# A graph network's message pass: another order on TensorE and VectorE, and one more chunk of rows multiplied on ScalarE

## The chip, the cores and the metric

One core of a Trainium2 chip runs the whole program. The metric is the device time of one execution in microseconds (us). TensorE, VectorE, ScalarE, GpSimd and SyncE each take their instructions in order from their own queue; they are tied together by semaphores that the kernel sets and waits for by hand.

## The reference

There are 12,500 nodes with 128 features and 412,500 edges sorted by destination, each with 32 features. The first layer is a message network, the second layer two graph convolutions with batch norms; each is followed by a layer norm.

```python
row, col = (edge_index[0], edge_index[1])
msg_in = jnp.concatenate([x[row], edge_attr], axis=-1)
h = msg_in @ W1 + b1
h = jax.nn.gelu(_layernorm(h, g1, be1), approximate=False)
msg = h @ W2 + b2
agg = jax.ops.segment_sum(msg, col, num_segments=x.shape[0])
u = jnp.concatenate([x, agg], axis=-1) @ Wu + bu
...
src, dst, norm = _gcn_norm(edge_index, N)
for W, b, g, be in ((W0, b0, g0, be0), (W1, b1, g1, be1)):
    h = _gcn_conv(h, src, dst, norm, W, b, N)   # segment_sum((h @ W)[src] * norm, dst)
    h = jax.nn.relu(_batchnorm(h, g, be))
```

The change is in the edge part of the first layer, up to `agg`.

## The kernel before, in words

`prepare` and `node_table` make a table in DRAM with one row for each node (its part of `msg_in @ W1`, and what the variance needs). `edge_codes` turns sources and destinations into codes. `message_pass` goes over all edges; it takes about the first six tenths of the time. Then `node_update`, twice `conv_table`, `conv_pass`, `leftover` and `batch_norm`, and `last_norm`; the diff leaves all of them as they are.

`message_pass` works in steps. A step `s` is one group of 1024 edges: 8 tiles (`TG`) of 128 edges in 4 chunks (`NC_CH`) of 2 tiles (`CHUNK`). There are 404 steps. Buffers turn in a ring of four (`RING`), `k` being the step's place in it. Each engine has its own loop over the steps, in which it does pieces of several steps, one behind the other:

- SyncE loads the indices and the edge features of step `s`. GpSimd gathers the table's rows, one indirect DMA for each tile (L545). It begins the first four tiles when two chunks of the step four before are scaled, and the others when all four are (semaphore `scaled`).
- TensorE, `edge_part` (L562): the edge features times weights into PSUM `msg_ps_e`, which holds two chunks. VectorE, `join` (L638), adds them to the gathered rows. A chunk's edge matmul waits until the chunk two before is joined.
- VectorE makes the variance (`var_products`, `var_dot`, `var_row`, `var_eps`, L644 to L656) and, for two steps at once, by Newton's method the inverse root `msg_rstd` (L686, spread over the even steps).
- Two steps later the rows are normalised into `msg_hid`. For the first `DVE_CH` chunks VectorE multiplies and adds in one instruction for each tile (`scale`, L701). For the others ScalarE multiplies tile by tile (`multiply`, L834), and VectorE adds the shift by chunks (`shift`, L711), having waited for ScalarE (semaphore `multiplied`). Both count up `scaled`, in the order of the chunks. ScalarE then runs the Gelu on each chunk (`gelu`, L843), behind the load that is named below.
- VectorE, `place` (L692), makes a one-hot matrix of the destinations in a window of 64 nodes. TensorE, `segment_sum` (L574), multiplies it with the Gelu's result, chunk by chunk, into `msg_ps_sum`: chunks 0 and 1 in the step behind the Gelu's, 2 and 3 in the one after that. VectorE, `add` (L453), adds the sum to the window (`msg_window`), which ScalarE's queue has loaded from the accumulator in DRAM (`load`, L447) and stores back (`store`, L440). A load waits, in ScalarE's queue, until the store before it has landed.
- Beside this, the pass prepares counts for the two convolutions. VectorE makes marks (`mark_rows` L723 in the steps k=0 and k=2, `mark_codes` L736 at the end of each step: six, six, six and four code marks for k = 0 to 3). In the following step TensorE makes from them nine products (six where k=0) of two matmuls each (`count`, L590) into two PSUM buffers, and ScalarE evicts each (`evict`, L854). A product waits until the eviction two before is done.

Nothing plans the order: it is written by hand, in `step` of TensorE, in `even_step` and `odd_step` of VectorE and in `step` of ScalarE. The loops of TensorE and VectorE have four steps in their body, those of SyncE and ScalarE eight (`double_ring_steps`). In ScalarE's order the multiplication stands behind the second eviction in odd steps, and behind the last in even steps.

Of the kernel before, what the change touches and what calls it, by code (L numbers as in the profile page):

```python
# [36 lines left out]
RING = 4  # L37
CHUNK = 2
NC_CH = TG // CHUNK
DVE_CH = NC_CH // 2  # L40
D = 128
ED = 32
H = 256
# [417 lines left out]
def message_pass(nc, sh, a, m):  # L461

    with ExitStack() as ctx:
# [86 lines left out]
        @block.tensor  # L550
        def _(pe):
            def edge_part(s, i, k, chunks):


                pe.wait_ge(edges_in[k], i * 48 + 48)
                for c in chunks:

                    wait_for(pe, joined, s * NC_CH + (c - 1))
                    for j in range(CHUNK):
                        t = c * CHUNK + j  # L560
                        r = slice(t % QK * ED, (t % QK + 1) * ED)
                        last = nc.tensor.matmul(ps_e[:, c % 2, j, 0:TV], ea_t[r, k, t // QK, :], m["wm"][r, :],  # L562
                                                start=True, stop=True)
                    last.then_inc(ea_done, 1)

            def segment_sum(s, k, chunks):

                if chunks[0] == 0:
                    pe.wait_ge(placed, s + 1)
                    wait_for(pe, added, s - 1)  # L570
                for c in chunks:
                    pe.wait_ge(activated, s * NC_CH + (c + 1))
                    for t in range(c * CHUNK, (c + 1) * CHUNK):
                        ins = nc.tensor.matmul(ps_sum[k % 2], onehot[:, k, t, :], hid[:, k, t, :],  # L574
                                               start=(t == 0), stop=(t == TG - 1))
                if chunks[-1] == NC_CH - 1:
                    ins.then_inc(summed, 1)

            def count(i, k, first, last):

                for n in range(PAIRS_OF[k][0] * 3 + first, min(PAIRS_OF[k][0] * 3 + last, PAIRS_OF[k][-1] * 3 + 3)):
                    p, c = divmod(n, 3)
                    if c == 0:
                        pe.wait_ge(marked, i * CT + (2 * p + 2))
                    if n == 0:
                        wait_for(pe, evicted, i * (3 * SUB))
                    elif n >= 2:
                        pe.wait_ge(evicted, i * (3 * SUB) + (n - 1))
                    for j in range(2):
                        ins = nc.tensor.matmul(ps_count[:, n % 2, 0:MW], row_marks[:, 2 * p + j, :],  # L590
                                               code_marks[:, p - PAIRS_OF[k][0], j, c * MW:(c + 1) * MW],
                                               start=(j == 0), stop=(j == 1))
                    ins.then_inc(counted, 1)

            def step(s, i, k):
                def count_part(first, last):
                    if k >= 1:
                        count(i, k - 1, first, last)
                    elif not isinstance(s, int):
                        count(i - 1, RING - 1, first, last)  # L600

                edge_part(s, i, k, (0, 1))
                count_part(0, 2)
                if not isinstance(s, int):
                    segment_sum(s - 4, k, (2, ))
                count_part(2, 4)
                if not isinstance(s, int):
                    segment_sum(s - 4, k, (3, ))
                count_part(4, 5)
                edge_part(s, i, k, (2, 3))  # L610
                count_part(5, 7)
                if not isinstance(s, int) or s >= 3:
                    segment_sum(s - 3, (k - 3) % RING, (0, ))
                count_part(7, 8)
                if not isinstance(s, int) or s >= 3:
                    segment_sum(s - 3, (k - 3) % RING, (1, ))
                count_part(8, 9)

            pe.sem_inc(summed, RING)
            ring_steps(pe, sh.G, step)  # L620
            count(sh.CN - 1, RING - 1, 0, 9)
            segment_sum(sh.G - 4, 0, (2, 3))
            for g in (sh.G - 3, sh.G - 2, sh.G - 1):
                segment_sum(g, g % RING, range(NC_CH))

        @block.vector
        def _(dve):
# [112 lines left out]
            def even_step(s, i, k):  # L740
                pair = i * 2 + k // 2 - 1
                join(s, i, k, 0)
                root_shift(pair)
                join(s, i, k, 1)
                root_guess(pair)
                if not isinstance(s, int):
                    add(dve, s - 4, k)
                root_square(pair, 0)
                place(s - 2, (k - 2) % RING)
                root_times(pair, 0)  # L750
                join(s, i, k, 2)
                root_step(pair, 0)
                join(s, i, k, 3)
                root_square(pair, 1)
                var_products(s, i, k)
                root_times(pair, 1)
                var_dot(s)
                root_step(pair, 1)
                var_row(s, k)
                root_square(pair, 2)  # L760
                var_eps(s, k)
                root_times(pair, 2)
                root_step(pair, 2)
                for t in range(DVE_CH * CHUNK):
                    scale(s - 2, (k - 2) % RING, pair, t)
                for c in range(DVE_CH, NC_CH):
                    shift(s - 2, (k - 2) % RING, c)
                mark_rows(i, k)
                mark_codes(i, k)

            def odd_step(s, i, k):
                pair = i * 2 + k // 2 - 1
                kl = (k - 2) % RING
                join(s, i, k, 0)
                scale(s - 2, kl, pair, 0)
                join(s, i, k, 1)
                scale(s - 2, kl, pair, 1)
                if not isinstance(s, int):
                    add(dve, s - 4, k)
                place(s - 2, (k - 2) % RING)  # L780
                scale(s - 2, kl, pair, 2)
                join(s, i, k, 2)
                scale(s - 2, kl, pair, 3)
                join(s, i, k, 3)
                var_products(s, i, k)
                shift(s - 2, kl, 2)
                var_dot(s)
                shift(s - 2, kl, 3)
                var_row(s, k)
                var_eps(s, k)  # L790
# [37 lines left out]
        def _(act):  # L828
# [29 lines left out]
            def step(s, i, k, h, at):  # L858
                pair = i * 2 + k // 2 - 1
# [4 lines left out]
                    elif not isinstance(s, int):  # L864
                        evict(i - 1, RING - 1, 1 - h, at if h else at - 1, first, last)

                evict_part(0, 2)
                if k % 2 and (not isinstance(s, int) or s >= 2):
                    multiply(s - 2, (k - 2) % RING, pair)
                evict_part(2, 5)  # L870
                if not isinstance(s, int):
                    store(act, s - 4, k)
                evict_part(5, 9)
                if k % 2 == 0 and (not isinstance(s, int) or s >= 2):
                    multiply(s - 2, (k - 2) % RING, pair)
                if not isinstance(s, int) or s >= 3:
# [1052 lines left out]
```

## Time and profile before

| | |
|---|---|
| median of 3 runs | 9806.88 us (9797.01 to 9808.05) |
| the profiled execution | 9805.07 us, span 9803.3 us |
| busy, share of the span | PE 77%, DVE 58%, POOL 56%, ACT 35% |
| mean granted TensorE clock | 0.892 of full speed |
| moved by DMA | 1939.60 MB, mean 198 GB/s |

The span in 40 slices; a digit is the busy share in tenths. The message pass is the long even stretch, from the second slice to the 24th:

```profile
PE   4777777777777777777777774999999579999982
DVE  5888888888888888888888866111111131111114
ACT  2555555555555555555555534000000020000002
POOL 0655555555555555555555521766666247666650
PEclk8888888888888888888888887999999789999995
```

PE is TensorE's matmuls, PEld its weight loads, DVE VectorE, ACT ScalarE, POOL GpSimd; a q behind a name means the engine's queue, which issues DMAs. L701 is line 701 of the kernel. In a timeline each row has its start and duration in us, the instruction, how many of its kind follow each other, and in brackets the idle time of the engine before it, with what ended it ("issue": nothing that the profile shows).

### The profile page before, as it was taken

How to read it: one execution, taken by the hardware profiler on the slowest of the kernel's cores; microseconds unless marked ns; L12 is line 12 of the kernel's file. 1: busy time of each engine (PE TensorE's matmuls, PEld its weight loads, DVE VectorE, ACT ScalarE, POOL GpSimd, SP SyncE). 2: the span in 40 equal slices, each digit the busy share in tenths (PEclk: the TensorE clock that was granted, in tenths of full speed). 3: DMA queues.
4: the chain of work that ended last, by engine and by line, in shares of the span. 5: the costliest groups of instructions: out<-in, count | busy, mean ns of one | idle time of the engine just before them, and what ended most of it. 6: DMA issues, size and time to landing. Idle time of an engine off the chain costs nothing. (4 is left out here: it accounts for less than half of the span.)

```text
span 9803.3 us, 178473 instructions
## 1 busy us (share of the span) xinstructions
PE 7510.0 (77%) x42663; PEld 3458.9 (35%) x42663; DVE 5688.4 (58%) x15055; ACT 3402.2 (35%) x7109; POOL 5499.4 (56%) x5563
## 2 busy tenths in 40 slices
PE   4777777777777777777777774999999579999982
PEld 3222222222222222222222253444444244444441
DVE  5888888888888888888888866111111131111114
ACT  2555555555555555555555534000000020000002
POOL 0655555555555555555555521766666247666650
PEclk8888888888888888888888887999999789999995
DMA  5555555555555556555655554877777568777883
GB/s 196 182 185 178 184 179 181 181 181 182 178 185 177 186 175 187 175 188 175 187 175 188 175 166 162 256 249 247 245 244 244 135 215 257 250 248 248 252 218 100
DMA packets 1011073, 1939.60 MB, mean 198 GB/s; under 512 B 242422, under 2 KB 843759, under 8 KB 996592
## 3 DMA queue, kind: packets, MB, share of 16 engines
q1 hardware_dynamic: 621334, 1090.82, 33.0%
q0 software_dynamic: 266496, 757.95, 28.0%
q10 hardware_dynamic: 122560, 83.43, 2.9%
q8 instruction: 221, 3.62, 0.2%
q14 instruction: 462, 3.78, 0.1%
HBM read 1535.57 MB, written 396.02 MB: 197 GB/s over the span
## 5 line engine op out<-in xcount | busy, mean ns | idle before, releaser
L545 POOL DMA_INDIRECT msg_rows<-table,msg_idx x3232 | 3279.2, 1015 | 2216.7 <-DVE msg_hid L711 913.7
L1071 PE MATMUL conv_ps_dense<-conv_adj,split 128*128 128x484 bf16 x14112 | 3028.0, 374 | 180.4 <-DMA conv_adj<-counts 85.9
L1036 POOL DMA_INDIRECT conv_rows<-conv_table,conv_idx x2304 | 2201.7, 956 | 1569.9 <-issue 739.9
L590 PE MATMUL msg_ps_count<-msg_code_marks,msg_row_marks 128*128 128x363 bf16 x6666 | 1667.4, 365 | 1518.4 <-DVE msg_code_marks L736 1371.4
L854 ACT ACTIVATE msg_counts<-msg_ps_count 128x363 bf16<-128x363 f32 x3333 | 1596.8, 504 | 1900.3 <-PE msg_ps_count L590 1774.7
L574 PE MATMUL msg_ps_sum<-msg_hid,msg_onehot 128*64 128x257 f32 x6464 | 1976.9, 437 | 14.4 <-ACT msg_hid L843 14.4
L1071 PEld LDWEIGHTS conv_ps_dense<-conv_adj,split 128*128 128x128 bf16 x14112 | 1352.4, 97 | 1729.2 <-issue 179.1
L1094 DVE TENSOR_TENSOR cols<-cols,conv_ps_dense 128x11 f32 x2112 | 353.2, 167 | 1940.4 <-DVE cols L1094 1294.3
L590 PEld LDWEIGHTS msg_ps_count<-msg_code_marks,msg_row_marks 128*128 128x128 bf16 x6666 | 504.7, 106 | 2732.7 <-issue 1820.4
L1670 ACT ACTIVATE cols<-cols,colc 128x896 f32<-128x896 f32 x28 | 29.1, 1041 | 3551.4 <-DVE cols L1677 3551.2
L638 DVE TENSOR_TENSOR msg_rows<-msg_rows,msg_ps_e 128x576 f32<-128x576 f32 x1616 | 1204.7, 746 | 40.8 <-PE msg_ps_e L562 25.7
L574 PEld LDWEIGHTS msg_ps_sum<-msg_hid,msg_onehot 128*64 128x64 f32 x6464 | 856.3, 153 | 931.8 <-issue 663.0
L843 ACT ACTIVATE msg_hid<-msg_hid 128x512 f32<-128x512 f32 x1616 | 883.8, 618 | 282.2 <-DVE msg_hid L711 210.4
L736 DVE TENSOR_SCALAR msg_code_marks<-ramp,code 128x1089 bf16<-128x1089 f16 x2222 | 968.9, 506 | 8.6
L834 ACT ACTIVATE msg_hid<-msg_rows,msg_rstd 128x256 f32<-128x256 f32 x1616 | 682.8, 496 | 229.9 <-DVE msg_rstd L686 213.0
L701 DVE SCALAR_TENSOR_TENSOR msg_hid<-msg_rows,msg_rstd,msg_ps_const 128x256 f32<-128x256 f32 x1616 | 717.6, 476 | 7.1
L562 PE MATMUL msg_ps_e<-wm,msg_ea_t 32*128 32x288 f32 x6464 | 627.3, 455 | 55.9 <-DMA msg_ea_n<-in_ea_n 47.0
L453 DVE TENSOR_TENSOR msg_window<-msg_window,msg_ps_sum 64x257 f32<-64x257 f32 x404 | 170.3, 421 | 853.5 <-PE msg_ps_sum L574 838.1
L711 DVE TENSOR_TENSOR msg_hid<-msg_hid,msg_ps_const 128x512 f32<-128x512 f32 x808 | 539.7, 679 | 1.1 <-ACT msg_hid L834 0.4
L1094 DVE TENSOR_TENSOR cols<-cols,conv_ps_near 128x64 f32 x288 | 63.9, 222 | 778.7 <-PE conv_ps_near L1058 638.6
L562 PEld LDWEIGHTS msg_ps_e<-wm,msg_ea_t 32*128 32x128 f32 x6464 | 255.7, 184 | 312.0 <-issue 260.3
L723 DVE TENSOR_TENSOR msg_row_marks<-msg_ps_const,row_of 128x1536 bf16<-128x1536 f32 x202 | 326.8, 1618 | 0.0
(212 smaller groups left out, 3408.8 us busy)
## 6 DMA issues: line engine op xcount, KB each, us to landing
conv_adj<-counts SPq DMA_DIRECT2D x1344, 423.5 KB
counts<-msg_counts SPq DMA_DIRECT2D x101, 2964.5 KB, 9.7
msg_ea_t<-in_ea_t SPq DMA_DIRECT2D x404, 128.0 KB
msg_ea_n<-in_ea_n SPq DMA_DIRECT2D x404, 128.0 KB
msg_rows<-table,msg_idx POOLq DMA_INDIRECT x3232, 3.0
conv_rows<-conv_table,conv_idx POOLq DMA_INDIRECT x2304
msg_window<-acc ACTq DMA_DIRECT2D x404, 64.2 KB
acc<-msg_window ACTq DMA_DIRECT2D x404, 64.2 KB
```

Source lines behind the costliest of these rows:

```text
L545: nc.gpsimd.indirect_dma_start(rows[:, k, t, :], None, m["table"], bass.IndirectOffsetOnAxis(idx[:, k * TG + t:k * TG + t + 1], axis=0)).t ...
L562: last = nc.tensor.matmul(ps_e[:, c % 2, j, 0:TV], ea_t[r, k, t // QK, :], m["wm"][r, :], start=True, stop=True)
L574: ins = nc.tensor.matmul(ps_sum[k % 2], onehot[:, k, t, :], hid[:, k, t, :], start=(t == 0), stop=(t == TG - 1))
L590: ins = nc.tensor.matmul(ps_count[:, n % 2, 0:MW], row_marks[:, 2 * p + j, :], code_marks[:, p - PAIRS_OF[k][0], j, c * MW:(c + 1) * MW], ...
L638: nc.vector.tensor_tensor(r, r, ps_e[:, c % 2, :, 0:TV], ALU.add).then_inc(joined, 1)
L701: ins = nc.vector.scalar_tensor_tensor(out=hid[:, k, t, 0:H], in0=rows[:, k, t, 0:H], scalar=rstd[:, k % 2, t:t + 1], in1=be1, op0=ALU.mul ...
L736: nc.vector.tensor_scalar(code_marks[:, n, j, :], m["ramp"][:, :], m["code"][:, bass.ds(i * CT + (2 * p + j), 1)], None, ALU.is_equal).the ...
L834: ins = nc.scalar.activation(hid[:, k, t, 0:H], rows[:, k, t, 0:H], ACT.Identity, scale=rstd[:, k % 2, t:t + 1])
L843: nc.scalar.activation(h, h, ACT.Gelu).then_inc(activated, 1)
L854: nc.scalar.activation(counts[:, h, c * BANK_B:(c + 1) * BANK_B, p * SLOTS:(p + 1) * SLOTS], ps_count[:, n % 2, 0:MW].rearrange("p (b s) - ...
L1036: nc.gpsimd.indirect_dma_start(rows[:, r, t, :], None, m["conv_table"][layer], bass.IndirectOffsetOnAxis(idx[:, r * TG + t:r * TG + t + 1] ...
L1071: last = nc.tensor.matmul(ps_dense[k][:, 0:dense], m["split"][:, c * CH_B + b, q * D:(q + 1) * D], adj[:, n % A_RING, :, :, b * SW:(b + 1) ...
```

## The change

`DVE_CH` goes from 2 to 1. So in `scale` VectorE has tiles 0 and 1 instead of 0 to 3, in `shift` the chunks 1, 2 and 3 instead of 2 and 3, and ScalarE multiplies the tiles 2 to 7 instead of 4 to 7.

The order in the three `step` functions is also changed. TensorE does the segment sums of chunks 2 and 3 together ahead of all counts; the edge matmuls of chunks 2 and 3 come behind the third count instead of the fifth; the segment sum of chunk 0 comes behind the fifth count and that of chunk 1 behind the seventh. VectorE does `add` behind `var_products` (odd steps) or behind the second Newton round's product (even steps). ScalarE splits its evictions 3, 3, 3 instead of 2, 3, 4 around the multiplication of odd steps and the store.

```diff
--- before.py
+++ after.py
@@ -37,7 +37,7 @@
 RING = 4
 CHUNK = 2
 NC_CH = TG // CHUNK
-DVE_CH = NC_CH // 2
+DVE_CH = 1
 D = 128
 ED = 32
 H = 256
@@ -600,21 +600,17 @@
                         count(i - 1, RING - 1, first, last)
 
                 edge_part(s, i, k, (0, 1))
-                count_part(0, 2)
                 if not isinstance(s, int):
-                    segment_sum(s - 4, k, (2, ))
-                count_part(2, 4)
-                if not isinstance(s, int):
-                    segment_sum(s - 4, k, (3, ))
-                count_part(4, 5)
+                    segment_sum(s - 4, k, (2, 3))
+                count_part(0, 3)
                 edge_part(s, i, k, (2, 3))
+                count_part(3, 5)
+                if not isinstance(s, int) or s >= 3:
+                    segment_sum(s - 3, (k - 3) % RING, (0, ))
                 count_part(5, 7)
                 if not isinstance(s, int) or s >= 3:
-                    segment_sum(s - 3, (k - 3) % RING, (0, ))
-                count_part(7, 8)
-                if not isinstance(s, int) or s >= 3:
                     segment_sum(s - 3, (k - 3) % RING, (1, ))
-                count_part(8, 9)
+                count_part(7, 9)
 
             pe.sem_inc(summed, RING)
             ring_steps(pe, sh.G, step)
@@ -743,8 +739,6 @@
                 root_shift(pair)
                 join(s, i, k, 1)
                 root_guess(pair)
-                if not isinstance(s, int):
-                    add(dve, s - 4, k)
                 root_square(pair, 0)
                 place(s - 2, (k - 2) % RING)
                 root_times(pair, 0)
@@ -754,6 +748,8 @@
                 root_square(pair, 1)
                 var_products(s, i, k)
                 root_times(pair, 1)
+                if not isinstance(s, int):
+                    add(dve, s - 4, k)
                 var_dot(s)
                 root_step(pair, 1)
                 var_row(s, k)
@@ -775,16 +771,15 @@
                 scale(s - 2, kl, pair, 0)
                 join(s, i, k, 1)
                 scale(s - 2, kl, pair, 1)
+                place(s - 2, (k - 2) % RING)
+                join(s, i, k, 2)
+                shift(s - 2, kl, 1)
+                join(s, i, k, 3)
+                var_products(s, i, k)
                 if not isinstance(s, int):
                     add(dve, s - 4, k)
-                place(s - 2, (k - 2) % RING)
-                scale(s - 2, kl, pair, 2)
-                join(s, i, k, 2)
-                scale(s - 2, kl, pair, 3)
-                join(s, i, k, 3)
-                var_products(s, i, k)
+                var_dot(s)
                 shift(s - 2, kl, 2)
-                var_dot(s)
                 shift(s - 2, kl, 3)
                 var_row(s, k)
                 var_eps(s, k)
@@ -864,13 +859,13 @@
                     elif not isinstance(s, int):
                         evict(i - 1, RING - 1, 1 - h, at if h else at - 1, first, last)
 
-                evict_part(0, 2)
+                evict_part(0, 3)
                 if k % 2 and (not isinstance(s, int) or s >= 2):
                     multiply(s - 2, (k - 2) % RING, pair)
-                evict_part(2, 5)
+                evict_part(3, 6)
                 if not isinstance(s, int):
                     store(act, s - 4, k)
-                evict_part(5, 9)
+                evict_part(6, 9)
                 if k % 2 == 0 and (not isinstance(s, int) or s >= 2):
                     multiply(s - 2, (k - 2) % RING, pair)
                 if not isinstance(s, int) or s >= 3:
```

## Rows read from the trace of the kernel before

**Rows 1.** Busy time by engine, nine double turns; then granted clock, DMA share, GB/s

```profile
2581.41:3564.24 982.83, 712.02 (x3492) 287.42 (x3492) 815.70 (x2016) 553.84 (x1170) 584.71 (x576) 0.87 0.59 181
```

**Rows 2.** Timeline of VectorE: start, duration, instruction, idle before; first and last add

```profile
2581.41 0.41 DVE L453 TENSOR_TENSOR msg_window<-msg_window,msg_ps_sum 64x257 f32<-64x257 f32 x1 [3.20 <-PE msg_ps_sum L574]
...
3564.24 0.41 DVE L453 TENSOR_TENSOR msg_window<-msg_window,msg_ps_sum 64x257 f32<-64x257 f32 x1 [2.98 <-PE msg_ps_sum L574]
```

**Rows 3.** Waits, 2500 to 4500: us in total, times, longest

```profile
ACT msg_counts L854 <- PE msg_ps_count L590: 643.4, 723, 2.0
...
PE msg_ps_count L590 <- DVE msg_code_marks L736: 496.2, 146, 6.0
...
DVE msg_window L453 <- PE msg_ps_sum L574: 302.1, 146, 3.2
```

**Rows 4.** Timeline of VectorE, steps k=1 and k=2 of one turn

```profile
3030.25 0.75 DVE L638 TENSOR_TENSOR msg_rows<-msg_rows,msg_ps_e 128x576 f32<-128x576 f32 x1
...
3034.34 0.43 DVE L453 TENSOR_TENSOR msg_window<-msg_window,msg_ps_sum 64x257 f32<-64x257 f32 x1 [1.89 <-PE msg_ps_sum L574]
...
3042.54 0.74 DVE L638 TENSOR_TENSOR msg_rows<-msg_rows,msg_ps_e 128x576 f32<-128x576 f32 x1
...
3045.10 0.42 DVE L453 TENSOR_TENSOR msg_window<-msg_window,msg_ps_sum 64x257 f32<-64x257 f32 x1 [0.82 <-PE msg_ps_sum L574]
...
3049.34 0.17 DVE L686 SCALAR_TENSOR_TENSOR msg_rstd<-msg_work,msg_root 128x16 f32<-128x16 f32 x1
...
3051.12 1.38 DVE L711 TENSOR_TENSOR msg_hid<-msg_hid,msg_ps_const 128x512 f32<-128x512 f32 x2
...
3053.82 2.72 DVE L736 TENSOR_SCALAR msg_code_marks<-ramp,code 128x1089 bf16<-128x1089 f16 x6
...
3056.46 0.74 DVE L638 TENSOR_TENSOR msg_rows<-msg_rows,msg_ps_e 128x576 f32<-128x576 f32 x1
```

**Rows 5.** Groups by line and shape, 1000 to 5000: busy us, mean ns, idle before

```profile
L701 DVE SCALAR_TENSOR_TENSOR msg_hid<-msg_rows,msg_rstd,msg_ps_const 128x256 f32<-128x256 f32 x1174 | 521.5, 476 | 5.2
...
L834 ACT ACTIVATE msg_hid<-msg_rows,msg_rstd 128x256 f32<-128x256 f32 x1176 | 496.8, 496 | 155.6 <-DVE msg_rstd L686 155.6
...
L711 DVE TENSOR_TENSOR msg_hid<-msg_hid,msg_ps_const 128x512 f32<-128x512 f32 x586 | 391.5, 679 | 0.3
```

**Rows 6.** Timeline of TensorE, step k=1 and the start of k=3

```profile
3034.54 0.77 PE L562 MATMUL msg_ps_e<-wm,msg_ea_t 32*128 32x288 f32 x8
...
3037.39 1.08 PE L574 MATMUL msg_ps_sum<-msg_hid,msg_onehot 128*64 128x257 f32 x4
...
3055.01 1.40 PE L590 MATMUL msg_ps_count<-msg_code_marks,msg_row_marks 128*128 128x363 bf16 x4 [4.65 <-DVE msg_code_marks L736]
```

**Rows 7.** Timeline of ScalarE, steps k=1 and k=2

```profile
3029.64 1.11 ACT L854 ACTIVATE msg_counts<-msg_ps_count 128x363 bf16<-128x363 f32 x2 [1.77 <-PE msg_ps_count L590]
...
3030.64 1.68 ACT L834 ACTIVATE msg_hid<-msg_rows,msg_rstd 128x256 f32<-128x256 f32 x4
...
3035.56 0.52 ACTq L440 DMA_DIRECT2D acc<-msg_window  x1
...
3039.83 0.51 ACTq L447 DMA_DIRECT2D msg_window<-acc  x1
...
3040.45 2.19 ACT L843 ACTIVATE msg_hid<-msg_hid 128x512 f32<-128x512 f32 x4 [1.02 <-DVE msg_hid L711]
...
3050.09 0.89 ACT L834 ACTIVATE msg_hid<-msg_rows,msg_rstd 128x256 f32<-128x256 f32 x2
```

**Rows 8.** Timeline of ScalarE where its loop of eight steps begins anew

```profile
3015.74 0.89 ACT L854 ACTIVATE msg_counts<-msg_ps_count 128x363 bf16<-128x363 f32 x2 [1.32 <-issue]
...
3018.20 0.89 ACT L854 ACTIVATE msg_counts<-msg_ps_count 128x363 bf16<-128x363 f32 x2 [1.57 <-issue]
```

**Rows 9.** DMA issues, 2500 to 4500: KB each, us to landing

```profile
msg_rows<-table,msg_idx POOLq DMA_INDIRECT x1172, 3.0
```

**Rows 10.** Two microseconds after TensorE went idle; the last columns begin with the clock

```profile
3052.00:3054.00 2.00, 0.00 (x0) 0.00 (x0) 2.00 (x3) 1.99 (x4) 1.68 (x2) 0.81 0.34 80
```

## The prediction

> **What bounds the kernel now.** I read the stage table first. Nine double turns of the message pass (72 steps, from the accumulation that ends one window to the same one nine double turns later) take 982.83 us [rows 1, 2], so eight steps take 109.2 us and one 13.65. In that stretch VectorE is busy 815.70 us (83%), TensorE 712.02, GpSimd 584.71 and ScalarE 553.84, at a granted clock of 0.87 [rows 1]. No engine is full. The message pass has 404 steps, 50.5 times eight: about 5515 us of the whole; nothing else is touched by the diff.
>
> The waits say who holds whom [rows 3]: VectorE's `add` waited 302.1 us in 2000 for `msg_ps_sum`, 146 times, about 2.07 us in every step. TensorE's `count` waited 496.2 us for VectorE's code marks. ScalarE's evictions waited 643.4 us for counts, as their partner. It is a ring: VectorE makes marks at the end of a step; TensorE can't start its counts before them, and since two counts and a mark wait stand ahead of the segment sums in its order, the sum that `add` needs comes late; VectorE stands until then.
>
> The timeline gives the length of each step. With time 0 at the first join of a step, the odd step k=1 goes from 3030.25 to 3042.54 and the even step k=2 from there to 3056.46 [rows 4]: 12.29 and 13.92 us.
>
> **The change, part by part.** Durations are those of the profiled execution, 9805.07 us (span 9803.3), 1.8 us under the median of the runs shown, 9806.88; I add my difference to it.
>
> 1) `segment_sum(s - 4, k, (2, 3))` goes ahead of all counts in TensorE's order, and `add` goes several instructions later in VectorE's. Both chunks were given to Gelu two steps earlier, so TensorE can do the edge matmuls (0.77) and two segment chunks (about 2 x 1.0, [rows 6]) in the time in which it waits for marks today (4.65 us, [rows 6]). VectorE's wait of 2.07 a step is then gone. Taken alone: 404 x 2.07 = 836 us. That is not what I forecast, since something else is late next.
>
> 2) VectorE's work. It drops two scale instructions (476 ns each) and gains one shift on 512 columns (679 ns) [rows 5]. In a run of equal instructions they follow each other faster: two shifts take 1.38 [rows 4], so one is about 0.6 to 0.68. Saved: about 0.2 to 0.3 us a step. Small.
>
> 3) ScalarE's work. It gains two multiplications in each step, 496 ns each [rows 5], and 0.39 apart inside a run of four (1.69 for four, less 0.50, over 3 [rows 7]). So +0.8 us per step; six take 2.5 us. ScalarE's queue is in order and its other work has not moved away: in each step nine evictions (two in 0.89 [rows 8]), the store and the load, which each hold the queue for about 1.0 us (0.62 from the load's issue to the first Gelu [rows 7], and by an estimate 0.4 ahead of it for reading the window's address), and four Gelus in 2.19 [rows 7]. I count per four steps 33 evictions x 0.48 (between alone and in a run), 24 multiplications x 0.42, 16 Gelus x 0.55 and four stores and loads x 2.05: 43 us, 10.7 a step. VectorE needs (815.70 / 72 - 0.2) = 11.1. The two are nearly equal, and they are chained, so the sum of waits decides. I walk the chain in time.
>
> *Odd step k=1, 0 at its start.* ScalarE's first two evictions run from -0.6 to +0.5 and the multiplication starts at +0.39 today [rows 4, 7]. Now a third eviction stands ahead: its count must wait for the first eviction, so it ends about 1.3; six multiplications end at 3.75. Meanwhile TensorE did the edges of chunks 2 and 3 behind joins 0 and 1 (ready 1.8), so VectorE's join 2 isn't held. Evictions 3 to 5 end near 5.85, the last held by a segment chunk ahead of its count. VectorE's `add` ends 5.65 (five joins and products of 0.4 to 0.75, shift 1, two scales, the one-hot). Store until 6.9; evictions 6 to 8, in lockstep with a segment chunk and three counts, end near 8.4; load, Gelu: end 11.7. One thing more: the load waits until the store has landed. Store and load stand 4.27 us apart today [rows 7], and the load follows the eviction ahead of it at once, so landing takes under 4.27; after the change they stand about 2.6 apart. The nearest row with a landing time is the gathers' 3.0 us [rows 9]. Bounds of what the load's wait costs: 0 and 1.7; by the nearest row 0.4, which I take. Gelu ends near 12.1. VectorE's own odd step is 10.2: 12.29 less the wait of 1.89 [rows 4] and less 0.2. So the odd step gives back 2.1 us, and ScalarE runs 1.9 us into the next one, where today it is 0.1 (3040.45 + 2.19 against 3042.54 [rows 4, 7]).
>
> The Trainium skill, "DMA: Bandwidth & Descriptors", section "Anatomy of one DMA", gives a transfer a fixed part of about 2.0 us and bytes over 436 GB/s, mostly the receipt of the write, and warns that a write to HBM can delay the semaphore surprisingly long. For the store's 64.2 KB that is an estimate of 2.15 us, by which the load never waits and the 0.4 falls away (about 80 us over the kernel); the warning speaks for the other end. No row here shows which.
>
> *Even step k=2, 0 at its start.* First evictions 1.9 to 2.8. The third count comes behind the first eviction, at 2.5, and the edges of chunks 2 and 3 now stand behind it: chunk 2 is there at 3.35, whereas VectorE reaches join 2 at 2.3. So VectorE stands 1.1 us: in place of the 0.82 for which the add waited there [rows 4]. Then lockstep of counts, evictions, two segment chunks and store: from the end of Gelu to the multiplication I get 7.1 us; today it is 7.5 (3050.09 less 3042.6 [rows 7]). The multiplication starts at 9.0. Newton's result is ready at 7.2 (today 3049.51, that is 6.97, less 0.82 and with 1.1 [rows 4]), so ScalarE is 1.8 late. Six multiplications end 11.5, and VectorE, which has only one chunk of its own to scale, must wait for each: its last shift ends 12.2 (today 9.96, [rows 4]). Row marks and code marks follow, 3.96 us as today (3052.50 to 3056.46 [rows 4]). Length 16.2, against 13.92. The pair k=1, k=2: 26.4 against 26.21. No gain: what the odd step saves, the even one pays.
>
> *k=3 and k=0.* k=3 has four code marks instead of six, about 0.85 less (six in 2.64, up to the next step's join [rows 4]): 9.35. Gelu then runs 2.85 into k=0. There are six evictions instead of nine and one segment chunk less in front of the multiplication, which starts at 8.4; last shift 11.6; tail 3.96 + 0.25 for two more rows of marks: 15.8. Once in eight steps ScalarE loses 1.32 and 1.57 us at k=0, where the profile shows no releaser [rows 8]; today `add`'s wait hides most, now it stands on the chain: +2.7.
>
> Sum for eight steps: 2 x 10.2 + 2 x 16.2 + 2 x 9.35 + 2 x 15.8 + 2.7 = 105.8; the steps of this stretch are 0.4 shorter than the mean of the nine double turns, so 106.2. Against 109.2: -3.0. Times 50.5: -152 us. 9805.07 - 152 = 9653.
>
> TensorE's clock. [...] My schedule leaves it idle 3.5 us there instead of 4.65. I assume that it falls as today; if it stayed up, the odd step's chain is about 1 us shorter.
>
> GpSimd is not held: first gathers come when shift 1 ends, 10.6 into an even step; eight at 1.25 and 3.0 of landing end at 24, while the rows are needed at 26.4.
>
> **Rivals.** (a) *Clock stays up, landing quick.* 1 us less for each of the four pairs in eight steps: -7.0 x 50.5 = -354, 9450. For: idle is 1.1 us shorter. [...] (b) *VectorE becomes the bound*, ScalarE keeps up everywhere: eight steps take 815.70 / 9 - 1.8 = 88.8 us, -1030, 8775. For: ScalarE's busy share is only 56%. Against: its queue with store and load is 10.7 a step, and its multiplications in the even step can't start before Newton's result. (c) *Slower: the load waits for the store in the odd steps.* If landing takes 4.27 us (the upper bound), Gelu ends 1.7 later instead of 0.4, and the even step begins 1.3 later, four times in eight steps, and with a little scatter in lockstep 1.7: +6.8 - 3.0 = 3.8 x 50.5 = +190, 9995. It decides from a landing of about 3.35 us, where the 3.0 is used up. Against it: the gathers' 3.0. (d) *Nothing*: one turn of the ring of marks, counts, evictions, shifts just has another order and the same length: 9805; the pair k=1, k=2 came out so.
>
> **How the numbers follow.** Forecast 0.46 (own range 9500 to 9790), (a) 0.18, (b) 0.04, (c) 0.26, (d) 0.06. Everything up to (c) with its scatter is within 9380 to 9985; left out are (b), the fast edge of (a) and part of (c). A measurement of this kernel tells 0.2% (20 us) from no change. Faster: 0.46 + 0.18 + 0.04 less 0.02 = 0.66; same 0.06 and slower 0.28.
>
> **What would show it.** Right: `add` without a wait; `msg_hid` L711 of VectorE waiting for ScalarE's L834 in even steps, about 2 us or more; joins L638 waiting for `msg_ps_e` about 1 us in even steps; odd steps near 10 us, even ones near 16; ScalarE's multiplications in even steps never waiting for `msg_rstd`. Wrong: a gap ahead of ScalarE's load in odd steps (then c); no wait at L711 and VectorE over 95% busy (b); a granted clock over 0.95 (a); `add` still waiting.

## The result: 10.4% slower

| | before | changed |
|---|---|---|
| median of 3 runs | 9806.88 us | 10822.09 us (10808.83 to 10833.2) |
| ratio | | 1.1038 (95% interval 1.1013 to 1.1063) |
| profiled execution | 9805.07 us, clock 0.892 | 10833.2 us, clock 0.841 |

The forecast was 9653 us, with a range up to 9985. The change costs 1015 us. That is 20.1 us for every eight steps of the message pass (50.5 times), where I had expected 3.0 us less. All of it lies in the message pass: from the pass's last `add` to the end of the span it is 4023 us before and 4017 in the changed kernel.

The first lines of the changed kernel's profile page: busy time of each engine, then the span in 40 slices.

```profile
PE 7846.4 (72%) x42663; PEld 3607.4 (33%) x42663; DVE 5714.8 (53%) x14651; ACT 3680.7 (34%) x7917; POOL 5451.7 (50%) x5563
...
PE   4666666666666666666666666589999949999992
...
DVE  5767776776767667767777677621111132111113
ACT  2555555555555555555554555410000010000001
...
PEclk8778787787877777887777787799999979999996
```

A slice is a tenth longer than before, and the pass still takes one to two slices more. TensorE and VectorE have lower digits, since they wait more. ScalarE, the only one that was given more work (3680.7 us busy against 3402.2), keeps its digit. TensorE's clock is lower too, and with it the same number of matmuls takes 7846.4 us against 7510.0.

Waits of the changed kernel between 2500 and 4500 us: us in total, times, longest one.

```profile
DVE msg_rows L634 <- PE msg_ps_e L562: 442.2, 122, 9.5
PE msg_ps_count L590 <- ACT msg_counts L849: 440.7, 204, 7.5
ACT msg_hid L838 <- issue: 411.4, 92, 8.7
...
PE msg_ps_count L590 <- DVE msg_code_marks L732: 227.7, 62, 4.1
...
ACT msg_counts L849 <- issue: 138.8, 97, 5.1
DVE msg_hid L707 <- ACT msg_hid L829: 108.8, 61, 3.0
...
ACT msg_hid L829 <- DVE msg_rstd L682: 11.1, 9, 1.3
```

Against [rows 3]: the wait of `add` for `msg_ps_sum` (302.1 us) is gone from the list. In its place VectorE stands 442.2 us at the joins, for edge matmuls that now stand behind counts; these stand behind evictions (440.7 us); and ScalarE stands 411.4 us ahead of the Gelu, L838, for nothing that the profile names, up to 8.7 us at a time. Straight ahead of the Gelu, in ScalarE's order, stands the load, and the load waits for the landing of the window's store. So I looked there first.

ScalarE of the changed kernel over the k=0 step and the k=1 step behind it. Each row: start, duration, instruction, and in brackets the idle time before it.

```profile
3007.02 2.19 ACT L838 ACTIVATE msg_hid<-msg_hid 128x512 f32<-128x512 f32 x4 [2.48 <-issue]
3013.28 0.89 ACT L849 ACTIVATE msg_counts<-msg_ps_count 128x363 bf16<-128x363 f32 x2 [4.07 <-issue]
...
3019.26 0.51 ACT L849 ACTIVATE msg_counts<-msg_ps_count 128x363 bf16<-128x363 f32 x1 [1.49 <-PE msg_ps_count L590]
3020.20 0.55 ACTq L440 DMA_DIRECT2D acc<-msg_window  x1
3020.98 2.50 ACT L829 ACTIVATE msg_hid<-msg_rows,msg_rstd 128x256 f32<-128x256 f32 x6 [1.22 <-issue]
3031.42 0.53 ACTq L447 DMA_DIRECT2D msg_window<-acc  x1
3032.08 2.19 ACT L838 ACTIVATE msg_hid<-msg_hid 128x512 f32<-128x512 f32 x4 [8.59 <-issue]
...
3040.71 0.52 ACTq L440 DMA_DIRECT2D acc<-msg_window  x1
...
3044.83 0.51 ACTq L447 DMA_DIRECT2D msg_window<-acc  x1
3045.45 2.19 ACT L838 ACTIVATE msg_hid<-msg_hid 128x512 f32<-128x512 f32 x4 [2.52 <-issue]
```

And SyncE's queue at the same time, in the changed kernel:

```profile
3020.00 0.35 SPq L511 DMA_DIRECT2D counts<-msg_counts  x1
```

And in the kernel before, at its k=0 step, first ScalarE's queue, then SyncE's:

```profile
3020.24 0.54 ACTq L440 DMA_DIRECT2D acc<-msg_window  x1
...
3020.89 0.51 ACT L854 ACTIVATE msg_counts<-msg_ps_count 128x363 bf16<-128x363 f32 x1 [1.09 <-PE msg_ps_count L590]
...
3025.03 0.53 ACTq L447 DMA_DIRECT2D msg_window<-acc  x1
...
3021.63 0.35 SPq L511 DMA_DIRECT2D counts<-msg_counts  x1
```

This is the main thing to see. SyncE sends the counts of a whole turn (2964.5 KB) when the turn's last eviction is done, and that is the sixth eviction of k=0. Before, it came behind the window's store (3020.24, eviction 3020.89, counts 3021.63): the small store was away 1.4 us earlier. Now evictions are split 3, 3, 3, and the sixth stands ahead of the store: the counts go out at 3020.00 and the window's 64.2 KB at 3020.20. The load, which waits until these have landed, is issued at 3031.42, 11.2 us later (10.8 to 11.3 us in the 30 turns between 2500 and 4500 us, where the kernel before had 4.8 to 5.0). ScalarE had nothing to do from 3023.48 on. Gelu, the next evictions, the counts behind them, the edges behind the counts and VectorE's join 2 (which waits 5.74 us in that k=1 step) all stand behind it.

Two smaller things are in the same rows. In the odd step the load comes 4.1 us after the store, not 2.6, having waited (idle 2.52 ahead of the Gelu, of which 0.62 + 0.4 is the queue's own time). And where ScalarE's loop of eight steps begins anew, 4.07 us pass without a releaser, where [rows 8] had 1.32 and 1.57.

### The profile page after: what moved, and what is told of

It is laid out like the page before. It is cut to its first block and busy times, and to the rows that moved or that the text cites. A ratio compares the mean times of both kernels' runs of the same rounds, so it can differ in the third digit from the quotient of the medians.

```text
span 10831.4 us, 178677 instructions
## 1 busy us (share of the span) xinstructions
PE 7846.4 (72%) x42663; PEld 3607.4 (33%) x42663; DVE 5714.8 (53%) x14651; ACT 3680.7 (34%) x7917; POOL 5451.7 (50%) x5563
## 5 line engine op out<-in xcount | busy, mean ns | idle before, releaser
L545 POOL DMA_INDIRECT msg_rows<-table,msg_idx x3232 | 3232.0, 1000 | 3290.0 <-DVE msg_hid L707 2384.1
L590 PE MATMUL msg_ps_count<-msg_code_marks,msg_row_marks 128*128 128x363 bf16 x6666 | 1774.2, 386 | 2158.6 <-ACT msg_counts L849 1410.7
L574 PE MATMUL msg_ps_sum<-msg_hid,msg_onehot 128*64 128x257 f32 x6464 | 1888.7, 430 | 14.7 <-ACT msg_hid L838 14.7
L590 PEld LDWEIGHTS msg_ps_count<-msg_code_marks,msg_row_marks 128*128 128x128 bf16 x6666 | 532.5, 108 | 3437.6 <-ACT msg_counts L849 1966.3
L838 ACT ACTIVATE msg_hid<-msg_hid 128x512 f32<-128x512 f32 x1616 | 882.2, 617 | 1319.5 <-issue 1319.4
L829 ACT ACTIVATE msg_hid<-msg_rows,msg_rstd 128x256 f32<-128x256 f32 x2424 | 1004.7, 496 | 138.0 <-issue 89.3
L707 DVE TENSOR_TENSOR msg_hid<-msg_hid,msg_ps_const 128x512 f32<-128x512 f32 x1212 | 813.6, 685 | 409.4 <-ACT msg_hid L829 359.2
L562 PE MATMUL msg_ps_e<-wm,msg_ea_t 32*128 32x288 f32 x6464 | 894.8, 563 | 108.5 <-DVE msg_rows L634 50.0
L562 PEld LDWEIGHTS msg_ps_e<-wm,msg_ea_t 32*128 32x128 f32 x6464 | 360.5, 225 | 501.4 <-issue 292.5
L697 DVE SCALAR_TENSOR_TENSOR msg_hid<-msg_rows,msg_rstd,msg_ps_const 128x256 f32<-128x256 f32 x808 | 367.9, 476 | 7.1
L688 DVE TENSOR_TENSOR msg_onehot<-msg_ps_const,place 128x512 f32<-128x512 f32 x404 | 277.1, 686 | 4.6
## 6 DMA issues: line engine op xcount, KB each, us to landing
counts<-msg_counts SPq DMA_DIRECT2D x101, 2964.5 KB, 10.3
msg_window<-acc ACTq DMA_DIRECT2D x404, 64.2 KB, 2.8
acc<-msg_window ACTq DMA_DIRECT2D x404, 64.2 KB
```

The costliest lines, as they stand in the source:

```text
L545: nc.gpsimd.indirect_dma_start(rows[:, k, t, :], None, m["table"], bass.IndirectOffsetOnAxis(idx[:, k * TG + t:k * TG + t + 1], axis=0)).t ...
L707: nc.vector.tensor_tensor(h, h, be1[:, None, :].broadcast_to([P, CHUNK, H]), ALU.add).then_inc(scaled, 1)
L829: ins = nc.scalar.activation(hid[:, k, t, 0:H], rows[:, k, t, 0:H], ACT.Identity, scale=rstd[:, k % 2, t:t + 1])
L838: nc.scalar.activation(h, h, ACT.Gelu).then_inc(activated, 1)
```

## The experiments

Each is timed beside runs of the kernel before on the same chip, and the ratio is to those; the medians of before lay between 9791 and 9806 us, so differences between kernels are good to some 15 us.

| kernel | median us | ratio to before (95%) |
|---|---|---|
| orders alone (two and two) | 10603.15 | 1.0823 (1.0805 to 1.0842) |
| multiplication alone (old orders) | 10102.07 | 1.031 (1.0293 to 1.0327) |
| changed, store ahead of eviction 5 | 10024.11 | 1.023 (1.0213 to 1.0247) |
| changed, load behind Gelu | 10234.37 | 1.0442 (1.0424 to 1.0459) |
| changed, both edits | 9891.48 | 1.0088 (1.0072 to 1.0105) |
| orders alone, store ahead | 9759.69 | 0.9956 (0.994 to 0.9973) |
| orders alone, both edits | 9632.28 | 0.9827 (0.981 to 0.9843) |
| before, 16 semaphore increments more | 9818.2 | 1.0013 (1.0003 to 1.0022) |
| before, two multiplications split | 9987.29 | 1.0194 (1.0177 to 1.0211) |
| changed, counts' store later | 10467.65 | 1.0691 (1.0674 to 1.0709) |
| orders, both edits, store still later in even steps | 10016.36 | 1.023 (1.0212 to 1.0247) |
| changed, store ahead in k=1, 2, 3 only | 10661.01 | 1.0885 (1.0867 to 1.0904) |
| changed, store ahead and counts' store later | 10295.53 | 1.0497 (1.0476 to 1.0517) |
| orders, both edits, add two instructions earlier | 9464.96 | 0.9667 (0.9646 to 0.9689) |
| orders, both edits, add ahead of join 2 | 9427.61 | 0.9619 (0.9603 to 0.9635) |

**1. The two halves of the change.** The orders with the old split of the rows:

```diff
-DVE_CH = 1
+DVE_CH = 2
...
                 place(s - 2, (k - 2) % RING)
+                scale(s - 2, kl, pair, 2)
                 join(s, i, k, 2)
-                shift(s - 2, kl, 1)
+                scale(s - 2, kl, pair, 3)
                 join(s, i, k, 3)
```

> The new orders of all engines with two and two chunks as before. Theory P (place): the loss comes from ScalarE's load, which waits for the window's store; with the new order the last eviction of k=0 stands ahead of the store, so the 2964 KB store of the counts is issued together with it and the window store lands 11 us later instead of under 5. P expects the same two waits here (about 7.8 us at k=0 and 1.5 to 1.9 in odd steps), 10300 to 10700 us. Theory M (amount): the two extra multiplications make ScalarE's chain too long; M expects 9300 to 9700 us, since the wait of add is gone and ScalarE has no more work than before.

Measured: 10603, +800 us, inside P's range and far from M's. And the new split with the old orders (`DVE_CH = 1` in the kernel before, `scale` 2 and 3 of the odd step replaced by `shift` 1):

> The orders of before, ScalarE multiplies three chunks. P expects the store ahead of the last eviction at k=0, gaps between store and load over 4 us, no long wait: 9800 to 10050 us. M expects most of the loss: 10400 to 10900 us.

Measured: 10102, +299 us, a little over P's range, far under M's. Both halves lose; the orders make up most. ScalarE of the kernel with the orders alone, at k=0, start and duration in us:

```profile
3029.29 0.54 ACTq L440 DMA_DIRECT2D acc<-msg_window  x1
...
3041.83 0.53 ACTq L447 DMA_DIRECT2D msg_window<-acc  x1
3042.49 2.19 ACT L839 ACTIVATE msg_hid<-msg_hid 128x512 f32<-128x512 f32 x4 [10.71 <-issue]
```

With fewer multiplications the load comes 12.5 us after the store, the longest gap of 32 turns (10.7 to 12.5, median 11.4): the wait isn't a matter of ScalarE's work.

**2. The store's place.** In the changed kernel:

```diff
-                evict_part(3, 6)
+                evict_part(3, 5)
                 if not isinstance(s, int):
                     store(act, s - 4, k)
-                evict_part(6, 9)
+                evict_part(5, 9)
```

> The changed kernel, with evictions split 3, 2, 4 so that the last eviction of k=0 comes behind the window's store. P expects the gap between store and load at k=0 to fall from 11 us to about 4 and with it about 7.5 us in each of 101 turns: 10000 to 10150 us. M expects no change: 10750 to 10850 us.

Measured: 10024. One eviction moved past one store gives back 798 us of 1015. Its ScalarE queue at k=0: store and load; then SyncE's store of the counts.

```profile
3022.80 0.54 ACTq L440 DMA_DIRECT2D acc<-msg_window  x1
...
3026.93 0.53 ACTq L447 DMA_DIRECT2D msg_window<-acc  x1
...
3024.20 0.36 SPq L511 DMA_DIRECT2D counts<-msg_counts  x1
```

The counts go 1.4 us behind the window's store again, and the gap to the load is 4.13 us here, the longest of 35 turns (median 3.4), instead of 11.2.

That edit does two things, since it also moves the store by one eviction in the other three steps. To tell them apart, it was made in k = 1, 2 and 3 only, with the two stores still sent together at k=0 (`evict_part(3, 5 if k else 6)`, and likewise its partner):

> The changed kernel with the evictions split 3, 2, 4 around the store in the steps k = 1, 2 and 3, and 3, 3, 3 as changed at k=0, so that the two stores still go out together there. store_first gave back about 800 us and counts_wait, which takes away only the meeting of the stores, 354. Theory S: the other 440 are the store's place in all steps: ahead of eviction 5 its queue time lies in ScalarE's wait of 2.1 us for count 5, behind it it comes on top. S expects 10400 to 10500 us here, with the gap of 11 us at k=0 still there. Rival (the long gap makes nearly all of it, and counts_wait only moved it to later stores): 10700 us or more.

Measured: 10661. The store's place in three steps is worth 161 us, against the 440 that theory S gave it; S falls in its size (the place does cost something, but far less), and with the split made, the last swap, at k=0, is worth 10661 - 10024 = 637 us, 6.3 us in each of 101 turns. Nearly all of that must be the meeting of the two stores, but not strictly all: the same swap without a meeting gave 161 us in three steps, so by an estimate some 50 us of the 637 are the store's place at k=0. Why the place is worth something in the other steps stays open.

**3. The same meeting, avoided from the other side.** In the changed kernel SyncE's store of the counts waits for the window's load of k=0:

```diff
                 sp.wait_ge(evicted, done * (3 * SUB))
+                if not isinstance(done, int):
+                    sp.wait_ge(win_in, done * (4 * 16) - 2 * 16)
```

> The changed kernel as it is, but SyncE's store of the counts also waits until the window's load of the same k=0 step has landed. Theory P: it is the two stores in flight together, not the split of the evictions, that holds the load: gap of 11 us at k=0 falls to 4, time near store_first's, 9960 to 10060 us. Rival (the eviction's place is what counted): 10700 us or more.

Measured: 10468, 354 us back where 760 to 860 were expected. Both theories miss: the long gap at k=0 was gone (2.8 to 3.3 us), but not all of its price. With the split of the evictions as well:

> counts_wait and store_first in one: SyncE's store of the counts waits for the window's load of k=0, and evictions are split 3, 2, 4. split_keep showed 161 us for the split in three steps with the meeting kept, so with the split the meeting is worth 637. Theory A (the meeting of the stores costs 6 us a turn wherever it is avoided): near store_first, 9990 to 10060 us. Rival B (the counts' store, when sent 5 us later, meets the window store of k=1 instead, so counts_wait gave back only a part): 10150 to 10320 us, with the longest wait of the load at k=1.

Measured: 10296, 271 us over the kernel that has the split alone. The counts' store, the window's store and its load one step later, in that kernel:

```profile
3090.29 0.36 SPq L514 DMA_DIRECT2D counts<-msg_counts  x1
...
3100.27 0.51 ACTq L440 DMA_DIRECT2D acc<-msg_window  x1
...
3105.69 0.51 ACTq L447 DMA_DIRECT2D msg_window<-acc  x1
3106.31 2.19 ACT L841 ACTIVATE msg_hid<-msg_hid 128x512 f32<-128x512 f32 x4 [2.88 <-issue]
```

The page gives no landing time for the counts in this kernel; in the changed kernel their median is 10.3 us. Sent at 3090.29, they are then about to land when the window's store of k=1 goes out at 3100.27. Its load comes 5.42 us later, with ScalarE idle 2.88 us ahead of the Gelu. The time is in rival B's range and the longest gap is at k=1, as B said: 5.2 us in the median, where the kernel without the delay has 4.1. But that is about 1.2 us of the 2.7 us a turn that 271 us are, and the gap at k=0 is even half a microsecond shorter. So B's meeting is there and explains a part; what the rest of the 271 us is stays open. In these kernels the big store costs least when it goes right behind a small one and is through before the next.

**4. The load's place.** In the changed kernel the load goes behind the Gelu (the two calls change places at the end of ScalarE's step):

> The changed kernel, with the load behind the Gelu in ScalarE's order, so that the wait for the store runs beside 2.2 us of Gelu. P expects 2.2 us back at k=0 and 1.5 to 1.9 in k=1 and k=3, about 5.5 us in a turn: 10200 to 10350 us, with 5.5 us of wait left at k=0. M expects under 100 us of change.

Measured: 10234, 588 us back, as P said. The load's wait now lies beside four Gelus. About 5.8 us of wait stay at k=0. With both edits:

> The changed kernel with both edits: the window's store ahead of the last eviction of k=0, and the load behind the Gelu. Theory P: store_first still had 0.3 to 1.4 us of wait ahead of the Gelu in odd steps; with it beside the Gelu 1 to 2 us of a turn come back, 9830 to 9950 us. Rival: what is left over the kernel before comes from the multiplications' chain and ScalarE's loop start alone, and the load's place no longer matters: 10000 to 10040 us.

Measured: 9891, as P said: 133 us under the one edit. The same two edits with the old split of the rows:

> The new orders with two and two chunks, and the store ahead of the last eviction. P: the collision was nearly all of the orders' loss, 7.5 us in 101 turns: 9750 to 9870 us. Rival (the orders cost also by themselves, through edges behind counts): 9950 us or more.

> As order_store, with the load behind the Gelu too. P: 9550 to 9750 us, faster than before, since the wait of add is gone and no wait of the load is left. Rival (lockstep of counts and evictions sets the length): 9780 to 9850 us.

Measured: 9760 and 9632. So the orders by themselves are good: without the meeting of the stores and with the load out of the Gelu's way they gain 174 us on the kernel before (ratio 0.9827). The third chunk on ScalarE costs 259 us in this order and 264 in the other (10024 against 9760).

**5. What the third chunk costs.** It puts two more ACTIVATEs in each step, 16 in the body of ScalarE's loop. The page's row on the queue that brings instructions has 462 packets before, 511 in the changed kernel:

```profile
q14 instruction: 462, 3.78, 0.1%
```
```profile
q14 instruction: 511, 4.19, 0.1%
```

First, more instructions without work: two semaphore increments in each step of the kernel before.

> The kernel before with two more semaphore increments in each of ScalarE's steps, 16 in its loop body, and no more work. Theory L: the body's size in instructions makes the start of each turn of eight steps wait for instruction loads (4.1 us in the changed kernel and 5.0 in mult_only, against 1.3 and 1.6 before): 511 instruction transfers instead of 462 and 1.5 to 3.5 us in each of 50 turns, 9880 to 9980 us. Rival (the increments' own time, some 0.04 us each, is all): 9803 to 9840 us and 462 transfers.

Measured: 9818, +12 us, and 462 packets. The theory got no support in this form: increments didn't add a transfer. Then the same number of ACTIVATEs as in the change, but no more elements; two tiles are multiplied in halves:

```diff
-                    ins = nc.scalar.activation(hid[:, k, t, 0:H], rows[:, k, t, 0:H], ACT.Identity,
+                    for lo, hi in (((0, H // 2), (H // 2, H)) if t % CHUNK else ((0, H),)):
+                        ins = nc.scalar.activation(hid[:, k, t, lo:hi], rows[:, k, t, lo:hi], ACT.Identity,
```

> The kernel before with two of the four tiles that ScalarE multiplies in a step split into halves of 128 columns: the same elements and two more ACTIVATEs in a step, 16 in the loop body, as the change adds. Theory L (instruction loads at the loop's start): 511 transfers, 4 to 5 us of wait at the start of each turn of eight steps, 9920 to 10000 us. Rival (only the instructions' own time, 0.2 to 0.3 us each, mostly hidden): 462 transfers, 9803 to 9860 us.

Measured: 9987, +194 us, and 511 packets, 49 more, about one for each turn of the loop. Where that loop begins anew:

```profile
q14 instruction: 511, 4.19, 0.1%
```
```profile
3001.39 0.89 ACT L855 ACTIVATE msg_counts<-msg_ps_count 128x363 bf16<-128x363 f32 x2 [4.70 <-issue]
```

4.70 us without a releaser, where [rows 8] has 1.32 and 1.57. Over the starts between 2500 and 4500 us such idle time is 4.4 us in the median, against 1.9 in the kernel before: 2.5 us more, where 194 us are 3.8 us for each eight steps. So about two thirds of the 299 us of the multiplication alone come with the number of ACTIVATEs (their own fixed time included) and not with the columns multiplied. In the kernels whose load stands ahead of the Gelu, the packets and the long start go together: 511 packets with a single wait of 3.8 to 5.6 us, 462 or 463 with none over 3.1. That the one causes the other is what I take from it, not something a run isolates.

**6. What is left on the chain.** In the best kernel so far (orders alone, both edits) ScalarE stood 2.1 to 2.6 us ahead of the eviction behind the store in even steps; most of it I took for the store's wait for `add`. First I put the store later:

> order_both with the store of even steps behind all evictions (the counts' store waits as in counts_wait). In order_both ScalarE stands 2.57 us ahead of an eviction in every even step, of which about 1.9 are the store's wait for add. P expects this to go and even steps to get 1 to 1.9 us shorter: 9300 to 9520 us. Rival (VectorE's Newton chain, ready at the same time, takes the place of the wait): 9600 to 9640 us.

Measured: 10016, 384 us worse. It changes two things at once, the store's place and the delayed counts of part 3, which meet the store of k=1 again (its load comes 6.7 us after it in the median). The run doesn't tell the two apart, so what the later store does by itself stays open. Then I put `add` earlier in even steps, first ahead of the second Newton product, then ahead of join 2:

```diff
                 root_times(pair, 0)
+                if not isinstance(s, int):
+                    add(dve, s - 4, k)
                 join(s, i, k, 2)
...
                 root_times(pair, 1)
-                if not isinstance(s, int):
-                    add(dve, s - 4, k)
```

> order_both with add two instructions of 0.5 to 0.6 us earlier in even steps. ScalarE waits there 2.57 us ahead of the eviction behind the store, 1.9 of it for add. If that wait is on the chain, 0.5 us in each even step comes back: 9520 to 9600 us. Rival (the load of the window lands only then, so add waits for it instead, or the multiplication waits for Newton's result): 9615 to 9700 us.

> order_both with add of even steps straight ahead of join 2, where VectorE stands about 1.1 us for msg_ps_e. add_mid gave 167 us, 0.8 us in each even step, for two instructions. If the store's wait for add is still on the chain, another 0.5 to 1 us in each even step: 9280 to 9420 us. Rival (add now waits for the window's load, issued behind the Gelu at the step's start and landing 2.9 us later): 9480 to 9700 us.

Measured: 9465 and 9428. Two instructions earlier gave 167 us, 0.8 in each even step and more than the 0.5 expected; the next place gave only 37 more, between the two theories. ScalarE's idle time without a releaser ahead of evictions, in which the wait for `add` lay, is down from 227.2 us in 2000 to 67.6. The smaller gain fits the rival: in even steps `add` now waits about 1 us for the window's load, which it did in neither of the two kernels before this one. What heads the list is again the exchange of counts and marks:

```profile
ACT msg_counts L850 <- PE msg_ps_count L590: 721.0, 714, 2.9
...
PE msg_ps_count L590 <- DVE msg_code_marks L732: 215.0, 79, 4.0
...
DVE msg_window L453 <- DMA msg_window<-acc: 74.5, 72, 2.0
...
ACT msg_counts L850 <- issue: 67.6, 30, 3.5
```

This is the fastest kernel of the study: 0.9619 of the kernel before (0.9603 to 0.9635), 3.8% faster. Its granted clock is 0.87 against 0.892 before.

## Why the prediction was wrong, step by step

- *Step 1, the wait of add goes.* Right: no such wait is left. And right that by itself this would not decide the time.
- *Step 2, VectorE's work.* Right in kind, and small as said.
- *Step 3, the load's wait, the step that failed.* I bounded the landing of the window's store by today's gap, "under 4.27", and took the gathers' 3.0. That bound holds only for the company that the store had in the trace of before. I followed the reordered instructions on ScalarE and did not follow the semaphore of the sixth eviction to SyncE's queue, where it releases 2964.5 KB. The load then comes 11.2 us after the store. The sum had no term for this at k=0; the runs put it at up to 637 us of the 1015 (with the evictions split as in part 2; the prices of the single causes don't simply add up). In the text the GpSimd queue was checked, SyncE's was not. Rival (c) was the right mechanism, "the load waits for the store". In the odd steps it came nearly as its upper bound had it (next point), but it had no such wait at k=0, and a ceiling of 1.7 us a time, so its 9995 was 830 us short.
- *Step 3, odd steps.* The term was 0.4 us; the rows show 1.5 (2.52 less the 1.02 that the queue itself takes, 0.4 of it an estimate). The load comes 2.9 to 5.3 us after the store in the odd steps between 2500 and 4500 us, 4.1 in the median. The Trainium skill, "DMA: Bandwidth & Descriptors", section "Anatomy of one DMA — SWDGE (gpsimd) path", has the fit from which the estimate of 2.15 us was made; it is given there for DMAs that GpSimd issues, and this store goes out from ScalarE's queue. The trace doesn't agree with it here: with 0.4 us taken off for reading the address, landing took some 2.5 to 4.9 us, and the measurement decides. The same section's warning about the delay of writes to HBM points the right way, but no run here isolates it; what makes 11 us out of 4 is the other store in flight.
- *Even steps.* Right in kind: joins wait for `msg_ps_e`, L707 waits for L829 (1.47 us at k=0 and 2.94 at k=2, in the lines below), and the multiplications hardly wait for Newton's result (11.1 us in 2000). In size short: k=2 took 18.2 us where 16.2 were predicted, and k=0, with a loop start in it, 23.3 where 15.8 and 2.7 were.
- *The loop's start.* Predicted 2.7 us as today, now exposed. It was 4.07 in the changed kernel: the start itself grew with the body, which I held to be fixed. Together with its other costs, the third chunk came to 259 to 299 us.
- *TensorE's clock.* Taken to fall as today. Between 2500 and 4500 us the mean granted clock is 0.80 against 0.88 before, so TensorE spent more time at 1.2 GHz. How much of the loss comes back through this no run separates, nor the 1 us that rival (a) gave to a clock that stays up.
- *GpSimd.* Right: no join waits for a gather.

VectorE of the changed kernel, one turn: the joins that begin k=0, k=1, k=2, k=3 and the next k=0 (at 3004.93, 3028.26, 3044.66, 3062.88 and 3073.22), and the long waits between them.

```profile
3004.93 0.75 DVE L634 TENSOR_TENSOR msg_rows<-msg_rows,msg_ps_e 128x576 f32<-128x576 f32 x1 [0.85 <-PE msg_ps_e L562]
...
3015.93 0.75 DVE L634 TENSOR_TENSOR msg_rows<-msg_rows,msg_ps_e 128x576 f32<-128x576 f32 x1 [8.32 <-PE msg_ps_e L562]
...
3021.92 2.29 DVE L707 TENSOR_TENSOR msg_hid<-msg_hid,msg_ps_const 128x512 f32<-128x512 f32 x3 [1.47 <-ACT msg_hid L829]
...
3028.26 0.75 DVE L634 TENSOR_TENSOR msg_rows<-msg_rows,msg_ps_e 128x576 f32<-128x576 f32 x1
...
3036.80 0.76 DVE L634 TENSOR_TENSOR msg_rows<-msg_rows,msg_ps_e 128x576 f32<-128x576 f32 x1 [5.74 <-PE msg_ps_e L562]
...
3044.66 0.74 DVE L634 TENSOR_TENSOR msg_rows<-msg_rows,msg_ps_e 128x576 f32<-128x576 f32 x1
...
3056.81 2.28 DVE L707 TENSOR_TENSOR msg_hid<-msg_hid,msg_ps_const 128x512 f32<-128x512 f32 x3 [2.94 <-ACT msg_hid L829]
...
3062.88 0.75 DVE L634 TENSOR_TENSOR msg_rows<-msg_rows,msg_ps_e 128x576 f32<-128x576 f32 x1
...
3073.22 0.76 DVE L634 TENSOR_TENSOR msg_rows<-msg_rows,msg_ps_e 128x576 f32<-128x576 f32 x1 [0.73 <-PE msg_ps_e L562]
```

The step k=1 (3028.26 to 3044.66) takes 16.4 us where I had 10.2: 5.74 of it are the join that waits, through TensorE and ScalarE, for the window's store. The join at 3015.93 waits 8.32 us, with the loop's start in it.

## What to carry to other kernels

When an instruction is moved past another in one queue, follow every semaphore that it raises into the other queues, and ask which transfer it lets go and what is in flight then. A gap in the old trace bounds a landing only for the same traffic. A wait for a landing doesn't belong ahead of work that doesn't need it: behind the Gelu, what was left of it in odd steps vanished, and about 2 us of the long one at k=0 were hidden as well.

## What the runs showed of the hardware

- A load that waits for a 64.2 KB store was issued 10.8 to 11.3 us after that store when the store went out 0.1 to 0.4 us behind a 2964.5 KB store (changed kernel, k=0); it was issued 3.2 to 4.1 us after it when the small store went 1.3 to 1.4 us ahead of the large one (the same with the store ahead of eviction 5). The two came from different engines' queues.
- 16 more ACTIVATEs in ScalarE's loop body of eight steps brought 49 more instruction packets, and a single wait of 3.8 to 5.6 us without a releaser at starts of the loop, where the kernel before has 0.8 to 1.3 and 1.6 to 2.0; 16 more semaphore increments brought no more packets.
- The kernel with the best time has a lower mean granted clock (0.87) than the kernel before (0.892): the mean clock does not tell which kernel is faster.
